# Half of a broadcast gate load replaced by a four-partition load and a VectorE shuffle, with the sum of four products rearranged

**Trace summary.** One profiled execution on the slowest core, in us unless ns is written; L12 is line 12 of the kernel. 1 busy time (PEld: TensorE's weight loads), 2 busy tenths in 40 slices (PEclk: granted clock), 3 DMA queues, 4 the chain that ended last, 5 costly groups with the idle time before them and its releaser, 6 DMA issues.

```text
span 403.0 us, 7618 instructions; the slowest of 8 cores (384.9 to 403.0 us)
## 1 busy us (share of the span) xinstructions
PE 357.8 (89%) x1231; PEld 217.6 (54%) x1231; DVE 283.8 (70%) x496; ACT 262.3 (65%) x431; POOL 172.3 (43%) x259
## 2 busy tenths in 40 slices
PE   5897999999899989799999979888998999867765
PEld 3454666665565656456556546445655566544342
DVE  3155898869669768669668759648859687866455
ACT  1455778786676867576767657664776777656633
POOL 2032245446355544454544534544354455555312
PEclk9999999999999999999999999998999999999969
DMA  7975758987989897798798797879987888778864
GB/s 172 311 250 212 243 189 293 321 263 266 325 269 302 313 308 236 295 309 253 278 308 259 275 287 237 313 206 318 309 259 247 288 262 238 216 259 237 236 234 156
DMA packets 39598, 106.31 MB, mean 264 GB/s; under 512 B 6272, under 2 KB 8448, under 8 KB 33152
## 3 DMA queue, kind: packets, MB, share of 16 engines
q1 hardware_dynamic: 39264, 105.30, 80.8%
q10 hardware_dynamic: 288, 0.52, 0.5%
HBM read 79.19 MB, written 26.62 MB: 263 GB/s over the span
## 4 chain that ended last, share of the span: by engine, by line
DMA 54%; PE 22%; issue 13%; DVE 5%; ACT 3%; DVEq 1%; SPq 1%; ACTq 0%
DMA gates<-gates_dram 40%; DMA gates_dram<-weight_T 12%; PE ps_tok L727 5%; PE ps_out L772 3%; PE ps_y L711 3%; PE ps_y L715 3%; PE ps_y L712 3%; DMA x_ring<-x 2%; PE ps_mix L772 2%; ACT ps_y L497 2%; DVE acc L638 1%; PE ps_logits L743 1%; DVE ps_y L638 1%; PE ps_logits L745 1%; DVE half L608 1%
## 5 line engine op out<-in xcount | busy, mean ns | idle before, releaser
L497 ACT ACTIVATE ps_y<-ps_y,shift 128x512 f32<-128x512 f32 x200 | 132.0, 661 | 50.8 <-PE ps_y L715 48.2
L711 PE MATMUL ps_y<-tok_hi,wT_hi 128*128 128x512 f32 x200 | 112.6, 563 | 35.0 <-DVE acc L638 30.4
L439 POOL TENSOR_TENSOR out_ring<-out_ring,x_ring 128x1024 f32<-128x1024 f32 x48 | 113.2, 2358 | 18.1 <-ACT out_ring L505 18.1
L638 DVE TENSOR_TENSOR acc<-ps_y,gates 128x1024 f32<-128x1024 f32 x50 | 61.1, 1221 | 74.9 <-DMA gates<-gates_dram 73.5
L727 PE MATMUL ps_tok<-x_ring,w1T 128*128 128x512 f32 x176 | 84.5, 603 | 2.0 <-DMA x_ring<-x 2.0
L711 PEld LDWEIGHTS ps_y<-tok_hi,wT_hi 128*128 128x128 f32 x200 | 38.1, 191 | 81.3 <-issue 79.6
L715 PE MATMUL ps_y<-tok_lo,wT_hi 128*128 128x512 f32 x200 | 79.7, 399 | 0.0
L712 PE MATMUL ps_y<-tok_hi,wT_lo 128*128 128x512 f32 x200 | 79.5, 398 | 0.0
L638 DVE TENSOR_TENSOR ps_y<-ps_y,gates 128x1024 f32<-128x1024 f32 x50 | 61.4, 1227 | 12.8 <-ACT ps_y L497 12.6
L727 PEld LDWEIGHTS ps_tok<-x_ring,w1T 128*128 128x128 f32 x176 | 33.6, 192 | 43.4 <-issue 43.3
L477 ACT ACTIVATE ps_tok<-ps_tok,shift 128x512 f32<-128x512 f32 x44 | 29.1, 662 | 42.7 <-PE ps_tok L727 42.6
(11 more groups left out here) (73 smaller groups left out, 318.8 us busy)
## 6 DMA issues: line engine op xcount, KB each, us to landing
gates<-gates_dram SPq DMA_DIRECT2D x50, 1024.0 KB, 9.8
x_ring<-x SPq DMA_DIRECT2D x48, 512.0 KB, 8.6
out<-out_ring SPq DMA_DIRECT2D x46, 512.0 KB, 8.0
out<-out_ring SPq DMA_DIRECT2D x8, 256.0 KB, 2.8
x_ring<-x SPq DMA_DIRECT2D x4, 256.0 KB, 8.4
gates_dram<-weight_T SPq DMA_DIRECT2D x25, 16.0 KB, 2.6
late_raw<-w_late ACTq DMA_DIRECT2D x1, 384.0 KB, 7.9
w_raw<-w ACTq DMA_DIRECT2D x1, 128.0 KB, 3.0
```

What stands on the lines that cost most here:

```text
L439: nc.gpsimd.tensor_tensor(out_ring[:, :, out_place(n)], out_ring[:, :, out_place(n)], x_ring[:, :, x_place(n)], ALU.add).then_inc(res_adde ...
L497: nc.scalar.activation(ps_y[:, e], ps_y[:, e], ACT.Silu, bias=shift[:, 1 + e:2 + e])\
L638: return nc.vector.tensor_tensor(where.rearrange("p e (b c) -> p e b c", c=BLOCK), ps_y[:, e:e + 2].rearrange("p e (b c) -> p e b c", c=BL ...
L711: nc.tensor.matmul(where, wT_hi[:, m0 + k], hi[k], start=(k == 0), stop=False)
```

**Starting point.**

| what | value |
|---|---|
| median time (3 runs) | 408.32 us (404.88 to 425.54) |
| profiled execution: its time / span of the slowest core | 404.52 us / 403.0 us |
| spans of the 8 cores | 384.9 to 403.0 us |
| granted TensorE clock, by core | 0.981 to 1.000 |
| busy: PE, DVE, ACT, POOL | 89%, 70%, 65%, 43% |

**Computes.**

```python
x_in   = silu(bn1(einsum('bchw,oc->bohw', x, w1)))          # 256 -> 128 channels
tokens = x_in.transpose(0, 2, 3, 1).reshape(-1, 128)
probs  = softmax(tokens @ router_w.T + router_b)            # 4 experts
topw, topi = top_k(probs, 2);  topw = topw / topw.sum(-1)
wd     = zeros((N, 4)).at[arange(N)[:, None], topi].set(topw)   # the gates
ye     = silu(bn_e(einsum('nc,eoc->neo', tokens, ew[:, :, :, 1, 1])))
moe    = einsum('neo,ne->no', ye, wd)                       # the weighted sum
out    = silu(bn3(einsum('bchw,oc->bohw', moe, w3))) + x    # 128 -> 256 channels
```

**Change tried.** Experts 2 and 3 no longer have their gates loaded to all partitions. One load puts them on partitions 0, 32, 64 and 96 (`rows_in`), in a buffer cleared once at the start, and a VectorE `stream_shuffle` in place copies partition 0 of each block of 32 to the other 31. The gates in DRAM are laid out by half chunk and expert, so `weight` is too. The two additions of pairs become one of 1024 elements that reads `ps_y` and writes `acc`, now double-buffered, and POOL makes the last addition into `mix`. Experts 2 and 3 of the next chunk wait for the one addition of pairs instead of for the first addition and `mix`.

```diff
...
+
+SPREAD = 2
...
-             "flips": 2.9923, "halves": 3.3364, "gaps": 2.1927, "turn_gates": 1.1972, "mul01": -0.5656,
-             "mul23": -0.6386, "add2": -1.0647, "add3": -1.0966, "add_all": -1.4366}
+             "flips": 2.9923, "halves": 3.3364, "gaps": 2.1927, "turn_gates": 1.1972, "spread_rows": -0.5, "mul01": -0.5656,
+             "mul23": -0.6386, "add_pairs": -1.0647}
 POOL_ORDER = {"part_sums": 3.0382, "whole_logits": 3.0208, "differences": 2.8629, "ties": 2.5664,
-              "signs": 1.1823, "weights": -0.0596, "signed_logits": 1.0272, "turn_sign": -0.0115, "residual": -5.4882}
+              "signs": 1.1823, "weights": -0.0596, "signed_logits": 1.0272, "turn_sign": -0.0115, "last_add": -2.5,
+              "residual": -5.4882}
...
-        gates = sb("gates", [P, GATE_SLOTS, CHUNK // BLOCK, E, BLOCK])
-        acc = sb("acc", [P, E - 1, CHUNK])
+        gates = sb("gates", [P, GATE_SLOTS, 2, E, HALF])
+        acc = sb("acc", [P, 2, 2, CHUNK])
...
-        weight = sb("weight", G8)
+        weight = sb("weight", [P, E, BLOCKS])
...
-        gates_dram = nc.dram_tensor("gates_dram", [PAIR_SLOTS, 2, CHUNK // BLOCK, E, BLOCK], F32, kind="Internal").ap()
+        gates_dram = nc.dram_tensor("gates_dram", [PAIR_SLOTS, 2, 2, E, HALF], F32, kind="Internal").ap()
...
+        rows_in = [sem(f"rows_in{n}") for n in range(GATE_SLOTS)]
+        rows_cleared = sem("rows_cleared")
+        rows_spread = sem("rows_spread")
         expert_done = [sem(f"expert_done{e}") for e in range(E)]
         y_made = [sem(f"y_made{e}") for e in range(E)]
         low_products = sem("low_products")
         high_products = sem("high_products")
-        sum2_made = sem("sum2_made")
-        sum3_made = sem("sum3_made")
+        sums_made = sem("sums_made")
...
-                sp.dma_start(gates_dram[slot].rearrange("n b e c -> (n b e) c"), weight_T[:, slot])\
+                        sp.wait_ge(rows_in[m % GATE_SLOTS], 16 * (m // GATE_SLOTS + 1))
+                sp.dma_start(gates_dram[slot].rearrange("n h e (b c) -> (n h e b) c", c=BLOCK), weight_T[:, slot])\
...
-                row = gates_dram[pair(n) % PAIR_SLOTS, n % 2].rearrange("b e c -> (b e c)").rearrange("(a c) -> a c", a=1)
-                sp.dma_start(gates[:, n % GATE_SLOTS].rearrange("p b e c -> p (b e c)"),
-                             row.to_broadcast([P, E * CHUNK])).then_inc(gates_in[n % GATE_SLOTS], 16)
+                if n == 0:
+                    sp.wait_ge(rows_cleared, 1)
+                of_chunk = gates_dram[pair(n) % PAIR_SLOTS, n % 2].unsqueeze(0)
+                sp.dma_start(gates[0:P:BLOCK, n % GATE_SLOTS, :, E - SPREAD:],
+                             of_chunk[:, :, E - SPREAD:].to_broadcast([P // BLOCK, 2, SPREAD, HALF]))\
+                    .then_inc(rows_in[n % GATE_SLOTS], 16)
+                sp.dma_start(gates[:, n % GATE_SLOTS, :, 0:E - SPREAD],
+                             of_chunk[:, :, 0:E - SPREAD].to_broadcast([P, 2, E - SPREAD, HALF]))\
+                    .then_inc(gates_in[n % GATE_SLOTS], 16)
...
+            nc.gpsimd.memset(gates[:, :, :, E - SPREAD:], 0.0).then_inc(rows_cleared, 1)
+
...
-                nc.gpsimd.tensor_tensor(weight[:, :, :], turned_sign[:, :, :], half[:, :, :], ALU.add)\
+                nc.gpsimd.tensor_tensor(weight.rearrange("p e b -> p b e"), turned_sign[:, :, :], half[:, :, :], ALU.add)\
                     .then_inc(weight_made, 1)
+
+            def last_add(n):
+
+                pool.wait_ge(sums_made, n + 1)
+
+                if n >= 2:
+                    for j in range(CO):
+                        pool.wait_ge(out_done[j], n - 1)
+                nc.gpsimd.tensor_tensor(mix[:, n % 2], acc[:, n % 2, 0], acc[:, n % 2, 1], ALU.add)\
+                    .then_inc(mix_made, 1)
...
-                   "turn_sign": turn_sign, "ties": ties, "signs": signs, "weights": weights}
-            chunks = dict.fromkeys(ops, pairs) | {"residual": range(n_pool_sums)}
+                   "turn_sign": turn_sign, "ties": ties, "signs": signs, "weights": weights, "last_add": last_add}
+            chunks = dict.fromkeys(ops, pairs) | {"last_add": every, "residual": range(n_pool_sums)}
...
-                nc.vector.transpose(weight_T[:, pair(n) % PAIR_SLOTS], weight[:, :, :].rearrange("p b e -> p (b e)"))\
+                nc.vector.transpose(weight_T[:, pair(n) % PAIR_SLOTS], weight[:, :, :].rearrange("p e b -> p (e b)"))\
...
-                    where.rearrange("p e (b c) -> p e b c", c=BLOCK),
-                    ps_y[:, e:e + 2].rearrange("p e (b c) -> p e b c", c=BLOCK),
-                    gates[:, n % GATE_SLOTS, :, e:e + 2].rearrange("p b e c -> p e b c"), ALU.mult)
+                    where.rearrange("p e (h c) -> p e h c", h=2),
+                    ps_y[:, e:e + 2].rearrange("p e (h c) -> p e h c", h=2),
+                    gates[:, n % GATE_SLOTS, :, e:e + 2].rearrange("p h e c -> p e h c"), ALU.mult)
 
             def mul01(n):
 
-                if n >= 1:
-                    dve.wait_ge(sum2_made, n)
-                    dve.wait_ge(sum3_made, n)
-                products(n, 0, acc[:, 0:2]).then_inc(low_products, 1)
+                if n >= 2:
+                    dve.wait_ge(mix_made, n - 1)
+                products(n, 0, acc[:, n % 2]).then_inc(low_products, 1)
+
+            def spread_rows(n):
+                dve.wait_ge(rows_in[n % GATE_SLOTS], 16 * (n // GATE_SLOTS + 1))
+                rows = gates[:, n % GATE_SLOTS, :, E - SPREAD:]
+                nc.vector.stream_shuffle(rows, rows, [0] * BLOCK).then_inc(rows_spread, 1)
 
             def mul23(n):
+                dve.wait_ge(rows_spread, n + 1)
                 products(n, 2, ps_y[:, 2:4]).then_inc(high_products, 1)
 
-            def add2(n):
+            def add_pairs(n):
+
                 dve.wait_ge(low_products, n + 1)
                 dve.wait_ge(high_products, n + 1)
-
-                if n >= 1:
-                    dve.wait_ge(mix_made, n)
-                nc.vector.tensor_tensor(acc[:, 2], ps_y[:, 2], acc[:, 0], ALU.add).then_inc(sum2_made, 1)
-
-            def add3(n):
-                dve.wait_ge(low_products, n + 1)
-                dve.wait_ge(high_products, n + 1)
-                nc.vector.tensor_tensor(ps_y[:, 3], ps_y[:, 3], acc[:, 1], ALU.add).then_inc(sum3_made, 1)
-
-            def add_all(n):
-                dve.wait_ge(sum2_made, n + 1)
-                dve.wait_ge(sum3_made, n + 1)
-
-                if n >= 2:
-                    for j in range(CO):
-                        dve.wait_ge(out_done[j], n - 1)
-                nc.vector.tensor_tensor(mix[:, n % 2], ps_y[:, 3], acc[:, 2], ALU.add).then_inc(mix_made, 1)
-
-            ops = {"low_late": low_late, "turn_logits": turn_logits, "who_beats": who_beats,
+                nc.vector.tensor_tensor(acc[:, n % 2], ps_y[:, 2:4], acc[:, n % 2], ALU.add).then_inc(sums_made, 1)
+
+            ops = {"low_late": low_late, "spread_rows": spread_rows, "turn_logits": turn_logits, "who_beats": who_beats,
                    "ranks": ranks,
                    "flips": flips, "halves": halves, "gaps": gaps, "turn_gates": turn_gates, "low_tokens": low_tokens,
-                   "mul01": mul01, "mul23": mul23, "add2": add2, "add3": add3, "add_all": add_all}
-            chunks = dict.fromkeys(ops, pairs) | dict.fromkeys(("low_tokens", "mul01", "mul23", "add2", "add3", "add_all"), every)
+                   "mul01": mul01, "mul23": mul23, "add_pairs": add_pairs}
+            chunks = dict.fromkeys(ops, pairs) | dict.fromkeys(("spread_rows", "low_tokens", "mul01", "mul23", "add_pairs"), every)
...
-                elif e == 2:
-                    pe.wait_ge(sum2_made, n)
                 else:
-                    pe.wait_ge(mix_made, n)
+                    pe.wait_ge(sums_made, n)
...
```

**Effect.** Change in run time: -2.9%.

The changed kernel takes 396.18 us (median of 4 runs, 391.42 to 402.20) against 406.6 us before; the ratio is 0.971, with a 95% interval of 0.964 to 0.978. The profiled execution took 402.2 us; in it one die ran 1.5% longer than the other at a lower granted clock (0.979 against 0.987), and the ratio leaves out this run and one more of the four.

The account below looks back on a forecast made before the run. The prediction took the gate load, through VectorE's and TensorE's waits, to set the pace. About 27 us taken back less about 5 given up makes 22: 408.3 - 22 = 386 us, range 372 to 401.

Parts of the forecast that it names:

- the sign: Whole kernel: the change makes it faster; chance 0.77 of over 2% faster, 0.14 within 2%, 0.09 over 2% slower.
- What bounds the kernel: Load of gates, 1024 KB per chunk: VectorE waits 73.5 us for it, TensorE 30.4 us for products VectorE frees late.
- DMA time reckoned from bytes: DMA queue: some 80 MB at 264 GB/s take about 305 us, so remaining gates should land before VectorE asks.
- 27 of 30.4 us taken back: TensorE's waiting behind VectorE and the gate load: about 27 of its 30.4 us disappear with the halved load.
- The ceiling: TensorE's waiting for products that VectorE frees late, 30.4 us, taken as what the gate load costs.
- The price: Added engine work: VectorE 18 us more busy, POOL 60 us; about 5 us lost to VectorE's fuller order and POOL's queueing.
- The rival: Output matmuls wait half a microsecond a chunk for POOL's last addition: 25 us return, about 410 us; not-faster chances 0.14 and 0.09.

**Why the time was in the range and the size was off by half.**

**The main cause.** The kernel gains because the broadcast load of the gates is lighter, and it gains little because a load of half the bytes still takes most of the DMA time. With the load halved, no shuffle and the old additions the kernel took 0.953 of the time before; with every gate load cut to four partitions it took 0.896 (in both, the partitions that get no gates weight their products by a constant). In the first of these the DMA queue's packets took 310 to 319 us a core, with the whole load 326 to 338 us: 19 us less on average (29 in the changed kernel), though the whole gate load takes 165 to 178 us and half of its bytes were gone. What is left of the load still holds the changed kernel: with that cut to four partitions too, and the shuffle and the new additions kept, the ratio fell from 0.979 to 0.909 on one chip. And of the 4.7% that the half load gives unpaid, the engine work that pays for it takes 2.6% back on that chip.

**The time and the sign were right.** 386 us in a range of 372 to 401 was forecast, and 396.18 us measured. But 22 us were to be gained, and 2.9% of 406.6 us are 12. Three sizes in the sum were wrong, as told below, and the measured time lies in the range partly by luck: the range is 29 us wide, and the errors did not all point the same way.

**What bounds the kernel was right.** The forecast named the gate load, on VectorE's 73.5 us of waiting and TensorE's 30.4 us behind it. With the load cut to four partitions VectorE's wait for gates is all but gone, and TensorE is busy for 96% of the span instead of 89%.

**The step that failed: DMA time reckoned from bytes.** The forecast divided 80 MB by the 264 GB/s of the kernel before, got 305 us, and concluded that the rest would land before VectorE asks. But 264 GB/s are 106.31 MB over the whole span of 403.0 us, so the quotient only scales the span; it says nothing of how long the queue is busy with a byte. The rate did not hold: it was 202 GB/s in the changed kernel and 207 with the half load alone, where VectorE still waited 52 to 67 us (64 to 82 before). So the term "27 of 30.4 us taken back" was too large: with nothing paid the half load gave 4.7% of some 411 us, 19 us.

**The ceiling was sized too small.** TensorE's 30.4 us of waiting at the expert matmuls, on the slowest core (15.6 to 30.4 over the eight), stood for all that the load can cost. The kernel with four-partition loads gave 42 us. On the slowest core of each, the span less TensorE's busy time fell from 45.2 us (403.0 less 357.8) to 16.4 us (365.5 less 349.1), and the busy time itself by 9 us. What one engine waits for another at one line is not the whole price of a late transfer. The first error hid this one, as only part of the ceiling was reached: 19 of 42 us, where 27 of 30.4 were forecast.

**The price was sized too small.** VectorE was to carry 18 us more and carries 45 (283.8 to 329.2 us, on the slowest cores). The shuffle takes 1.357 us and not 1.2, 67.9 us in all; the additions give back 42 (68.5 and 33.9 us become 60.7); and 16.5 us are the comparison, stretched from 446 to 1,110 ns. About 5 us of time were forecast for this. With the half load, as in the change, the price was 2.6% (0.979 less 0.953 on one chip), some 11 us, and by the two intervals 5 to 16. So 19 less 11 us were left there, in place of 27 less 5. With the load nearly gone the whole price cost only 1.3%, some 5 us, though those two ratios come from different chips. The arithmetic alone, with the whole load kept, made the kernel 0.9% slower; with the half load, the old additions gave 0.969 beside 0.971 for the new ones with the buffer cleared later. So the new arithmetic bought nothing that these intervals show.

**The rival did not come.** By the rival the output matmuls wait for POOL's last addition, half a microsecond a chunk. TensorE waited 1.1 us for it in all, on every core: the addition stands behind the 2.4 us residual and is still in time.

**Open.** Why half the bytes take well over half of the DMA time. That it is the number of packets was tried: one 4 KB piece per partition in place of two of 2 KB left 292 to 299 us of packets a core against 291 to 304 and gave no gain (0.981 against 0.971). Whether it is the source, a few kilobytes of DRAM that 128 partitions read at once, was not tried; nor was a lighter load on one core alone, so contention among the eight cores isn't ruled out either.

**What to carry to other kernels.**

A load that repeats one DRAM row over all partitions is to be priced by its own DMA time, found by taking it away, and not by its bytes at the queue's mean rate: here half the bytes saved 19 to 29 us of packets, where the whole load takes 165 to 178. Before paying for a smaller load with engine work, run the kernel once with the load nearly gone and once with the reduced load unpaid; the two show the ceiling and how much of it the reduction can reach. Here the next cut of the load would pay more than any saving on the price: with the price paid, the half of the load that was kept stands for 7% of the time, and the price for 2.6%.

**What the runs showed of the hardware.**

**VectorE operations that stretch until POOL is done.** In a core of the kernel with the buffer cleared later, the timeline of VectorE and then of POOL (start, duration, operation):

```profile
203.64 1.65 DVE L605 TENSOR_SCALAR beats<-diff 128x128 f32<-128x128 f32 x1
```

```profile
202.84 2.37 POOL L461 TENSOR_TENSOR out_ring<-out_ring,x_ring 128x1024 f32<-128x1024 f32 x1
```

The residual ends at 205.21 us, and the comparison, 0.2 us of work, at 205.29. Core by core, the mean of the 25 comparisons was 277 to 482 ns before, 229 to 235 ns with the half load, the shuffle and no addition on POOL, and 681 to 1,265 ns in the two runs of the changed kernel; with a second operand in memory it was 953 to 1,383 ns. The same happened at the start, where POOL's clearing of 3.51 us drew two casts of 16 elements out to 2.3 us on the slowest core, from 0.17. The shuffle, from and to on-chip memory too, was not stretched (1.36 us with POOL's addition, 1.34 without), nor were the products and sums that read PSUM (1.21 to 1.23 us).

The Trainium skill states this in "SBUF — State Buffer", section "SBUF: two separate sides": VectorE and GpSimd share one pair of ports, which an operation takes for its whole duration, and VectorE needs it in a two-port mode or, against a GpSimd operation that reads SBUF, with two SBUF inputs. By that rule the form with a second operand waits for the residual, and the form with a constant waits if it runs in a two-port mode. The traces agree for both, with means of 1,282 and 1,110 ns on the slowest cores; the mode itself no run shows.

**A broadcast load that gets shorter by much less than its bytes.** Packets of all transfers on the main queue took 326 to 338 us a core with 1,024 KB of gates a chunk, 310 to 319 us with 512 KB and no shuffle, and 174 to 178 us with 32 KB. The loads of x, unchanged in size, landed after 8.6, 8.3 and 5.4 us on the slowest cores of the same three kernels.
